# Phase 1 of a fused attention and slot-expert kernel in written-out operation orders on every engine

**Profiler page.** How to read it: one execution, slowest core, us unless ns; L and a number is a source line. 1 busy time by engine, 2 the same in 40 slices (tenths; PEclk the granted TensorE clock), 3 DMA queues, 4 the chain that set the end, 5 groups by cost and what they waited for, 6 DMA issues and landing times.

```text
span 210.6 us, 4581 instructions
## 1 busy us (share of the span) xinstructions
PE 184.5 (88%) x1434; PEld 141.0 (67%) x1434; DVE 139.3 (66%) x410; ACT 113.9 (54%) x295; POOL 143.4 (68%) x284
## 2 busy tenths in 40 slices
PE   0487889999999999999997877699759999999994
PEld 0334557788777788777786754134537899999993
DVE  0508777877668776774777444565336998888872
ACT  2204446786686876678765660055304666566651
POOL 2538597958898886877559691950027999996570
PEclk9999999999999999999999995579999999999999
DMA  5379927999960000000000000000000001110122
GB/s 149 71 213 368 338 68 247 340 372 321 376 159 3 0 2 3 2 3 2 0 3 0 2 3 0 0 3 0 3 0 0 2 29 48 51 53 34 42 78 75
DMA packets 19657, 18.23 MB, mean 87 GB/s; under 512 B 1273, under 2 KB 15442, under 8 KB 19634
## 3 DMA queue, kind: packets, MB, share of 16 engines
q1 hardware_dynamic: 18802, 17.29, 26.2%
q10 hardware_dynamic: 832, 0.66, 1.1%
HBM read 15.84 MB, written 2.10 MB: 85 GB/s over the span
## 4 chain that ended last, share of the span: by engine, by line
PE 73%; POOL 7%; DVE 5%; SPq 4%; issue 4%; ACT 3%; DMA 2%; DVEq 0%; POOLq 0%
PE ps L895 12%; PE ps L1106 7%; PE ps L954 6%; PE ps L1072 5%; PE ps L1015 4%; SPq L257 4%; PE ps L925 4%; PE ps L941 3%; PE ps L1096 3%; PE ps L903 3%; PE ps L979 3%; PE ps L1081 3%; PE ps L1089 3%; DMA X<-in_L_attn_x_dram 2%; PE ps L916 2%
## 5 line engine op out<-in xcount | busy, mean ns | idle before, releaser
L895 PE MATMUL ps<-Wproj,xnT 128*128 128x512 f32 x64 | 33.2, 643 | 2.7 <-DVE ex L702 1.1
L442 POOL TENSOR_TENSOR pr<-ft,rsm 128x256 f32<-128x256 f32 x32 | 19.4, 632 | 7.0 <-DVE rsm L822 7.0
L435 POOL TENSOR_TENSOR xnT<-xn,head 128x256 f32<-128x256 f32 x16 | 12.0, 755 | 16.6 <-DVE xn L801 16.4
L895 PEld LDWEIGHTS ps<-Wproj,xnT 128*128 128x128 f32 x64 | 11.3, 197 | 12.2 <-issue 9.6
L954 PE MATMUL ps<-XN2T,Ad 128*128 128x256 f32 x64 | 17.8, 400 | 0.0
L1106 PE MATMUL ps<-sq,prT 128*128 128x128 f32 x128 | 16.8, 275 | 0.0
L1072 PE MATMUL ps<-sq,XN2T 128*128 128x256 f32 x64 | 16.6, 381 | 0.0
L365 POOL TENSOR_SCALAR xn<-X,nm,rs 128x127 f32<-128x127 f32 x32 | 14.8, 473 | 1.3
L727 DVE BATCH_NORM_STATS2 st<-X 128x6 f32<-128x128 f32 x32 | 7.6, 280 | 12.1 <-DMA X<-in_L_attn_x_dram 12.1
L1106 PEld LDWEIGHTS ps<-sq,prT 128*128 128x128 f32 x128 | 15.5, 192 | 0.0
L373 POOL TENSOR_SCALAR xn<-X,nm,rs 128x127 f32<-128x127 f32 x32 | 15.0, 478 | 0.5 <-POOL aoT L334 0.2
(11 more groups left out here) (169 smaller groups left out, 531.2 us busy)
## 6 DMA issues: line engine op xcount, KB each, us to landing
W1s<-in_L_ffn_e_W_dram SPq DMA_DIRECT2D x4, 1024.0 KB, 8.4
Wgs<-in_L_ffn_e_Wg_dram SPq DMA_DIRECT2D x4, 1024.0 KB, 8.2
W2s<-in_L_ffn_e_W_dram SPq DMA_DIRECT2D x16, 256.0 KB, 8.2
out_dram<-V2s SPq DMA_DIRECT2D x16, 128.0 KB, 1.7
X<-in_L_attn_x_dram SPq DMA_DIRECT2D x3, 512.0 KB, 6.8
X<-in_L_attn_x_dram ACTq DMA_DIRECT2D x1, 384.0 KB, 3.9
X<-in_L_attn_x_dram ACTq DMA_DIRECT2D x1, 128.0 KB, 2.5
W<-in_L_ffn_e_b_dram SPq DMA_DIRECT2D x3, 32.0 KB, 1.9
```

The costliest lines, as they stand in the source:

```text
L435: pool.tensor_tensor(heads(BDk[:, k, :], S), under(kT[:, :, b], H), over(head8[:, :], S), ALU.mult).then_inc(bdk_ok, 1)
L442: last = pool.tensor_tensor(heads(at[:, k, j * HS:(j + 1) * HS], S), heads(ep[:, k, j * HS:(j + 1) * HS], S), over(rsm[:, k, j * H:(j + 1) ...
L895: last = pe.matmul(ps[:, j, :], xnT[:, k, j * P:(j + 1) * P], Wproj[:, :], start=True, stop=True)
```

**Starting point.**

| | us |
|---|---|
| median of 3 runs | 212.34 (211.64 to 212.54) |
| the profiled execution, its own time | 212.29 |
| its span, first to last instruction | 210.6 |
| busy: PE, DVE, ACT, POOL | 184.5, 139.3, 113.9, 143.4 |

**Reference program.**

```python
x = x + linear_attention(layernorm(x))          # 16 heads of 8: q, k, v; q' and k' = exp(proj - |.|^2/2)
                                                # out = (q' @ (k'^T v)) / sum(q'), then Wo, bias
x = x + slots(layernorm(x))                     # 16 learned slots query x (softmax over 256 tokens),
                                                # each slot goes through its own gated expert (128-512-128),
                                                # then the tokens query the 16 slots (softmax over slots)
```

**Patch.** In phase 1 the step functions are gone. Every engine has one function for each operation (`project(b)`, `turn_qz(b)`, `apply2(b)` and so on) and calls them in a written-out list of its own, from the first batch to the last, set-up included. The operations and their tiles are the same. Beside that:

- The load of R (`Rrep`) goes from SP's queue to ACT's, the loads of batches 4 to 7 too.
- On DVE the statistics of batches 1 and later stand behind the preparation of the attention's weights. On POOL the deviation and normalizing of batches 0 and 1 come first, the masks later.
- The second and third part of the experts' biases are made in the middle of phase 1 (`rest1`, `part1`, `part2`) and not in its last steps. `experts_masks` goes the other way, from behind phase 1 to a place within its last part.
- `post` is split. Inverting and spreading the softmax sums (`slot_weights_of_sums`) needs only the exponentials, so DVE does it, and PE turns the sums (`slot_sums`), without waiting for the group's masked slots. `slots_residual` (before: `slots_start`) comes last on PE.
- `turn_qz` does the transposes L962 and the product L973 together, behind both their waits.

```diff
-            load(sp, w_attn, (W[:, AQ, :], a_Wq), (W[:, AK, :], a_Wk), row(BQ, a_bq), row(BK, a_bk), row(BV, a_bv),
-                 (Rrep[:, :], R.unsqueeze(0).broadcast_to([H, DH, DH])))
+            load(sp, w_attn, (W[:, AQ, :], a_Wq), (W[:, AK, :], a_Wk), row(BQ, a_bq), row(BK, a_bk), row(BV, a_bv))
...
-            for g in range(1, 4):
+            for g in (2, 3):
                 sp.dma_start(X[:, 4 * g:4 * g + 4, :], x_rows[:, 4 * g:4 * g + 4, :]).then_inc(x_in[g], 16)
...
             sc.dma_start(X[:, 0:1, :], x_rows[:, 0:1, :]).then_inc(x_in[0], 16)
-            load(sc, w_attn, (W[:, AV, :], a_Wv), (W[:, AO, :], a_Wo))
+            load(sc, w_attn, (Rrep[:, :], R.unsqueeze(0).broadcast_to([H, DH, DH])), (W[:, AV, :], a_Wv),
+                 (W[:, AO, :], a_Wo))
             sc.dma_start(X[:, 1:4, :], x_rows[:, 1:4, :]).then_inc(x_in[4], 16)
+            sc.dma_start(X[:, 4:8, :], x_rows[:, 4:8, :]).then_inc(x_in[1], 16)
...
+            def slot_weights_of_sums(g):
+                first, end = POST[g]
+                n = end - first
+                wait(ve, pr_ok, end)
+                ve.reciprocal(rps[:, first:end, :], psm[:, first:end, :]).then_inc(rps_ok, 1)
+                ve.wait_ge(rps_ok, g + 1)
+                wait(ve, rzp_ok, g)
+                ve.tensor_tensor(rsel[:, :, 0:n * S].rearrange("p f (n s) -> p f n s", s=S),
...
+            def turn_qz(b):
+                k = b % 2
+                wait(pe, qz_ok, b + 1)
+                wait(pe, kvm_ok, b + 1)
+                wait(pe, prT_ok, turned["pr"])
+                wait(pe, qm_ok, b)
+                turned["qz"] += 1
+                for j in range(2):
+                    pe.transpose(ps[:, 5, j * P:(j + 1) * P], qz[:, k, j * P:(j + 1) * P], ident[:, :])
+                pe.matmul(ps[:, 5, NT:NT + P], kvm[:, k, :], WoT[:, :], start=True, stop=True).then_inc(mbp_ok, 1)
...
-            for t in range(2, NB + 8):
-                if t == 6:
                     pe.wait_ge(su_act, 2)
-                step(t)
-                if t in posts:
-                    post(posts[t])
...
+            turn_biases(); turn_weights(); feature_weights(); turn_xn(0); project(0); turn_xn(1); turn_xn(2)
+            turn_slot_weights(); project(1); key_sums(0); slot_queries(); turn_xn(3); key_values(0); turn_qz(0)
+            project(2); attention_out(0); key_sums(1); key_values(1); score_weights(); turn_qz(1); project(3)
...
```

More of the change, by code:

```diff
@@ L544, in _, with keep_slot_values @@
[L544 to L549 removed]
+            def keep_slot_values(b):
+                wait(sc, v2p_ok, b + 1)
+                wait(sc, pv_ok, b - 1)
+                sc.activation(V2s[:, b % 2], ps[:, 2, 0:2 * P].rearrange("p (j d) -> p j d", j=2),
+                              ACT.Copy).then_inc(v2_ok, 1)
@@ new lines, in exp_scores, with squares @@
+            def exp_scores(b):
+                k = b % 2
+                wait(sc, nmax_ok, b + 1)
+                wait(sc, tp_ok, b - 1)
+                for hf in range(2):
+                    last = sc.activation(pr[:, k, hf, :], ps[:, 4, hf * NT:(hf + 1) * NT], ACT.Exp,
+                                         bias=nmax[:, k, hf:hf + 1], accum_out=psm[:, b, hf:hf + 1])
+                last.then_inc(pr_ok, 1)
+            def squares(b):
+                wait(sc, proj_ok, b + 1)
+                wait(sc, ss_ok, b - 1)
+                sc.activation(sq[:, b % 2], ps[:, 0:2, 0:2 * P], ACT.Square).then_inc(sq_ok, 1)
@@ L999, in _, with project, attention_out @@
-            post(len(POST) - 1)
+            def project(b):
+                k = b % 2
+                if b == 0:
+                    pe.wait_ge(su_act, 1)
+                wait(pe, xnT_ok, b + 1)
+                wait(pe, ex_ok, b)
+                for j in range(2):
+                    last = pe.matmul(ps[:, j, :], xnT[:, k, j * P:(j + 1) * P], Wproj[:, :], start=True, stop=True)
+                last.then_inc(proj_ok, 1)
+            def attention_out(b):
+                k = b % 2
+                wait(pe, qm_ok, b + 1)
+                wait(pe, kvm_ok, turned["kv"])
+                wait(pe, x2_ok, b)
+                turned["out"] += 1
+                for j in range(2):
+                    last = pe.matmul(ps[:, 6, j * P:(j + 1) * P], qm[:, k, j * P:(j + 1) * P],
+                                     qm[:, k, NT:NT + P], start=True, stop=True)
+                last.then_inc(out_ok, 1)
@@ new lines, in slots @@
+            def slots(b):
+                k = b % 2
+                wait(pe, prT_ok, b + 1)
+                wait(pe, v2_ok, b + 1)
+                wait(pe, pvr_ok, b)
+                wait(pe, ao_ok, turned["sums"])
+                turned["pv"] += 1
+                for j in range(2):
+                    for r in range(EG):
+                        last = pe.matmul(ps[r * Q:(r + 1) * Q, 7, 0:EG * S], V2s[:, k, j, r * Q:(r + 1) * Q],
+                                         prT[:, k, j, r * EG * S:(r + 1) * EG * S], start=(j == 0), stop=(j == 1))
+                last.then_inc(pv_ok, 1)
```

715 lines of the change are left out of this document (355 added, 360 removed).

**Effect.** The kernel now needs 3.0% less time.

The changed kernel takes 205.86 us (median of 4 runs, 205.39 to 205.98) against 212.34 of the kernel before; the ratio is 0.970 (95% interval 0.967 to 0.972). The profiled execution took 205.75 us with a span of 204.2. Forecast were 204.3 us in all. All ratios leave out an execution that is over 1.5% slower than the fastest of its kernel; here that is one, the profiled one of e5. Here are the marks of both timelines; project(b) is now L967.

What follows compares the result with a forecast made beforehand. PE's work bounds the steady steps, so gains were sought at phase 1's start and end: 212.29 - 5.0 (up to project(8)) - 3.0 (end) = 204.3 us, range 202.3 to 206.5, chance 0.6.

Steps and rivals of the forecast that it cites:

- To project(0): Start up to batch 0's projection: earlier first load, less DVE work ahead, earlier normalizing; gain 2.4 us, project(0) at about 9.5.
- Project(0) to project(3): The first three projection steps: gains of 0.4 and 1.4 us from POOL's masks and PE's waits moving back.
- From 0 to 1: Step from project(0) to project(1): 6.0 us already, with project(0) at half speed; left as it is.
- From 1 to 2: Step from project(1) to project(2): 4.3 us in place of 4.74, as POOL's masks come later; gain 0.4.
- From 2 to 3: Step from project(2) to project(3): 4.8 us in place of 6.15, as PE's wait for `Ad` moves back; gain 1.4.
- The rule weighed: Loads at the start: queues share DMA engines, so competition might take the first landing's 0.8 us, making the sum 205.1.
- Project(3) to project(15): Steady steps: 0.8 us less PE waiting up to project(8), then 0, as PE's work is the same.
- The end: From project(15) to the opening product: delays of 4.1 us taken off the chain, of which 3.0 won, bounds 1.5 and 5.0.
- Behind the opening product: The middle part and phase 2, taken to be as before; gain 0.
- The rival of the clock: Denser work at the end keeps PE's clock from falling: 3.0 to 3.5 us less, 201 us; chance 0.12.
- The slower rival: `turn_qz` waiting for `kvm` makes PE wait in each of 14 steps: 9.7 us lost, 214 us; chance 0.05.
- Half of it: One late instruction stops an in-order engine, POOL late for `xn2(12)` or clock falling earlier: 4 us remain, 208; chance 0.2.

Runs made afterwards that it cites:

- e5: Changed kernel with TensorE's turns of xn(2) behind project(1) and ScalarE's copy of that tile behind batch 1's squares; 205.32 us, ratio 0.960.
- e6: Changed kernel with the slots' residual on TensorE moved ahead of slots(15); 204.95 us, ratio 0.960.
- e7: Changed kernel with the experts' masks put back behind the last apply2 on GpSimd; 205.50 us, ratio 0.963.
- e9: Changed kernel with batch 0's squares before xn(1)'s copy, deviations of batches 4 and 5 behind apply(2), residual ahead of slots(15); 204.28 us, ratio 0.961.
- e12: e10 with the rows' memsets and select moved from ahead of apply(3) into later idle times of GpSimd; 203.77 us, ratio 0.957.
- e2: Changed kernel with the loads of batches 1 to 3 directly behind batch 0 on ACT's queue, ahead of R and two weights; 206.96 us, ratio 0.969.
- e8: Changed kernel with batches 1 to 3 loaded ahead of R and weights, turns of xn(2) behind project(1), residual ahead of slots(15); 207.29 us, ratio 0.971.
- e10: e9 with, as a fourth edit, TensorE's turns of xn(2) behind project(1); 204.67 us, ratio 0.963.
- e3: Changed kernel with all loads issued as in the kernel before, the new orders kept; 210.27 us, ratio 0.986.
- e11: Changed kernel with the last bias parts (GpSimd's two subtractions, ScalarE's part2) back in their old places; 208.19 us, ratio 0.979.
- e1: Changed kernel with the loads of batches 4 to 7 back on SP's queue; 208.75 us, ratio 0.981.
- e4: Kernel before with only the loads of R and batches 4 to 7 moved to ACT's queue, old orders kept; 215.14 us, ratio 1.008.

**Why the prediction came out as it did.**

- **To project(0), 2.4 forecast, 2.33 measured.** Right, and in its parts: TensorE's first instruction at 5.47 (5.6), project(0) at 9.56 (9.5). That it fits to 0.1 is luck: with the same start project(0) came at 8.84 to 9.91 in e5, e6, e7, e9 to e12.
- **Project(0) to project(3), +1.8 forecast, -0.94 measured: the step that failed.** "From 0 to 1 it is 6.0 already, ... and I leave that" took over a distance from a kernel in which other things came ahead of it. It became 7.49: 0.81 for the turns of xn(2) ahead of project(1) (e5, e2, e8), 0.68 for the squares behind a copy on ScalarE (e5's rows; project(0) took 3.75 there and 3.54 in the changed kernel, so the two sizes are not exact parts of its 7.49). With both mended e10 has 6.18, where a load is next in line. "From 1 to 2 ... I count 4.3" became 5.56, with project(1) at the slow level after TensorE's idle 2.65 us. The level is nearly all of the excess: without project(1)'s own time the step is 2.41 or 2.42 in the changed kernel, e2, e3, e6, e7 and e11, and with project(1) at 1.96 it is 4.37 (e2). "From 2 to 3 ... 4.8 remain" was right (4.78). The common cause was missed: with project(0) 2.3 us earlier, the limit is when x arrives and in which order GpSimd and ScalarE take it up. Batches 1 to 3 of x came 3.3 us later than before; with them early, e2 needs 15.82 to project(3) under the changed kernel's lists. e12 shows that the lists could have given the forecast with x late: 15.10 us against the forecast 6.0 + 4.3 + 4.8 = 15.1 (0.4 of it because project(0) took 3.39 there, the clock rising within it).
- **The rule weighed.** The prediction asked whether competition would take away the 0.8 of the first landing. It did not; it fell on the loads beside it. The half megabyte of batches 4 to 7 delayed batches 1 to 3 by 1.0 to 1.8 us (e1 against nine traces). The Trainium skill ("DMA: Bandwidth & Descriptors", section "Issuing engines are not separate DMA queues") says that other engines' queues share the DMA engines and save time of issue only; the trace agrees with the sharing by this delay, and the right question from it was which transfer loses, not whether the first one does.
- **Project(3) to project(15), 0.8 forecast, 1.62 measured.** Not less waiting, as the step said: TensorE waited for next to nothing in both kernels (73.52 of 73.67, 71.77 of 72.05 busy). 16 products of slots moved behind project(15), and the same products got cheaper, see the last section. The orders alone do this: the stretch is 71.9 to 72.1 in all twelve kernels with the new orders, e3 with the old loads among them, and 73.67 in the two with the old ones (e4 has the new loads). And only 0.51 came up to project(8), where the 0.8 was priced; 1.11 came behind it, where the prediction had 0, since "PE's work is the same". (Its first sentence says batches 5 and 12; the rows are of 8 and 15, as its bracket has it.)
- **The end, 3.0 forecast, 2.43 measured.** Up to the last slots 1.74 came (22.52 before, 20.78 after), of which the parts explain 1.20 (e11); `part2`, priced at 0.92, is not on e11's chain. Behind the last slots 0.69 came (3.11 before, 2.42 after) of the 1.0. The masks cost nothing that shows (e7), and the residual takes 0.2 to 0.9 back (e6), which the term had allowed for. The sizes were off, not the mechanism.
- **Behind the opening product, 0 forecast, 0.96 measured.** The rival of the clock came true in part: it fell again, but came back 1.7 us sooner, counted from the opening product. Its timing was not settled by an experiment, and the 0.96 is no firm size: this stretch is 82.5 and 82.7 us in the two kernels with the old orders, and 80.5 to 82.8 in the twelve with the new ones.
- **The slower rival** did not occur: `turn_qz` waited for `kvm` once, 0.5 us, at the start.

So the sum was 8.0 and 6.4 of the span came: 2.8 less at the start, then 0.8 more, 0.6 less and 1.0 more. That the time came inside the forecast's own range is in part luck: two stretches gave 1.8 more than was counted for them, and so made up for most of the 2.8. The cause of the loss stood in the prediction only in part, as a rival ("Half of it": one late instruction stops an in-order engine, GpSimd with "normalizings in bulk at the start"). That rival has GpSimd late for xn2(12) at the end; it was late for xn(2) at the start.

**What to carry to other kernels.**

When an early stage is made to start sooner, its old distance to the next stage is no constant: walk each engine's list from the new start, and ask for every instruction ahead of the critical one when its input arrives. A load moved forward on another queue may be paid for by its neighbours, so name the neighbour and when it is needed. And after one order is mended, look at once for the next engine in line; here it took edits on ScalarE, TensorE and GpSimd together to get what one list seemed to promise.

**What the runs showed of the hardware.**

The same product takes a different time in another order on TensorE. The groups of the steady stretch (busy us, mean ns), first before, then after:

```profile
L954 PE MATMUL ps<-XN2T,Ad 128*128 128x256 f32 x48 | 13.3, 400 | 0.0
L925 PE MATMUL ps<-ft,xn 128*128 128x128 f32 x48 | 8.3, 296 | 0.0
```

```profile
L1037 PE MATMUL ps<-XN2T,Ad 128*128 128x256 f32 x48 | 12.5, 383 | 0.0
L1000 PE MATMUL ps<-ft,xn 128*128 128x128 f32 x48 | 7.4, 277 | 0.0
```

In the kernel before 10 of 12 key sums (L925) stand right behind the slots' small products and take 0.55 us to the next start, the other two 0.45; in the changed kernel one of 12 does (0.55), and 11 take 0.44 or 0.45. Together these two groups are 1.7 us shorter, where TensorE's busy time in this stretch fell by 1.75; other groups moved both ways, and neighbouring products overlap, so the groups don't add up exactly. Why the neighbour matters was not tested.

The clock can fall early in a kernel: after 2.65 us of waiting at 13.3 to 15.96 TensorE ran at the 1.2 GHz level from 16.2 to 19.5. The Trainium skill ("TensorE: Matmul & The Clock Gate", "Part 1: The HAM clock gate") has the slow level as the default that activity releases, and the trace agrees: the level rose at 19.5, when TensorE had worked without a break since 15.96. How a list of loads lands also varies from run to run more than I had thought: Wo, with the same loads ahead of it in e2 and e8, at 6.68 and at 8.37.
